# Joining the second transformer layer and its expert network into one program, and moving the first joint from 12 to 16 early steps

**Trace summary.** How to read it: one execution, slowest core, us unless ns; L and a number is a source line. 1 busy time by engine, 2 the same in 40 slices (tenths; PEclk the granted TensorE clock), 3 DMA queues, 4 the chain that set the end, 5 groups by cost and what they waited for, 6 DMA issues and landing times. The chain is left out here.

```text
span 810.5 us, 27740 instructions
## 1 busy us (share of the span) xinstructions
PE 711.9 (88%) x8810; PEld 579.8 (72%) x8811; DVE 485.2 (60%) x1966; ACT 481.7 (59%) x969; POOL 432.2 (53%) x407
## 2 busy tenths in 40 slices
PE   1599999978889999999688999987259999999995
PEld 1266666666778888888535778876138888888885
DVE  4479999887645555555334467676525555555552
ACT  0488866646556666666345878652046666666662
POOL 0656766567846465555541115557714655565555
PEclk9999999989999999999987999999579999999998
DMA  6234211112434333333120002212312433333331
GB/s 179 69 88 133 85 47 45 47 55 81 87 45 50 45 47 45 48 44 46 19 104 3 4 17 57 58 58 69 91 42 40 51 45 45 45 48 47 45 47 14
DMA packets 67409, 45.29 MB, mean 56 GB/s; under 512 B 9984, under 2 KB 61056, under 8 KB 67328
## 3 DMA queue, kind: packets, MB, share of 16 engines
q0 software_dynamic: 24544, 17.20, 15.2%
q1 hardware_dynamic: 42208, 26.69, 12.3%
q10 hardware_dynamic: 576, 0.27, 0.1%
HBM read 21.18 MB, written 23.86 MB: 56 GB/s over the span
## 5 line engine op out<-in xcount | busy, mean ns | idle before, releaser
L2156 POOL DMA_INDIRECT out<-moe_b_out,moe_b_place x71 | 110.0, 1549 | 105.3 <-issue 48.2
L489 POOL DMA_INDIRECT kept<-la_moe_out,la_moe_place x71 | 110.9, 1562 | 82.9 <-issue 35.9
L526 PE MATMUL wide<-wgu,la_moe_hi 128*128 x284 | 96.0, 420 | 3.2 <-DVE la_moe_lo L622 1.9
L2189 PE MATMUL wide<-wgu,moe_b_hi 128*128 x284 | 94.7, 414 | 0.0
L1569 POOL DMA_INDIRECT routed<-stream,lb_place x64 | 63.2, 987 | 38.4 <-issue 15.4
L848 POOL DMA_INDIRECT routed<-stream,la_place x64 | 62.9, 982 | 31.1 <-issue 16.4
L544 PE MATMUL wide<-wd,la_xT 128*128 x568 | 76.8, 279 | 1.9 <-DVE la_moe_out L649 1.1
L2323 DVE TENSOR_TENSOR moe_b_hid<-wide,moe_b_glow 128x512 f32<-128x512 f32 x71 | 49.1, 691 | 48.8 <-PE wide L2189 47.6
L657 DVE TENSOR_TENSOR la_kz<-wide,la_kz 128x512 f32<-128x512 f32 x71 | 49.1, 691 | 48.4 <-PE wide L526 45.1
L2205 PE MATMUL wide<-wd,moe_b_hidT 128*128 x568 | 75.4, 276 | 1.4 <-DVE moe_b_out L2311 1.1
L544 PEld LDWEIGHTS wide<-wd,la_xT 128*128 128x128 f32 x568 | 69.8, 194 | 3.3 <-issue 3.1
(11 more groups left out here) (313 smaller groups left out, 1640.2 us busy)
## 6 DMA issues: line engine op xcount, KB each, us to landing
la_moe_rows<-routed SPq DMA_DIRECT2D x71, 67.0 KB, 1.8
moe_b_rows<-routed SPq DMA_DIRECT2D x71, 67.0 KB, 1.8
la_stage<-in_wg SPq DMA_DIRECT2D x8, 256.0 KB, 2.7
la_stage<-in_wu SPq DMA_DIRECT2D x8, 256.0 KB, 3.5
wd<-in_wd SPq DMA_DIRECT2D x8, 256.0 KB, 3.8
kept<-stream SPq DMA_DIRECT2D x8, 256.0 KB, 2.8
lb_kept<-kept SPq DMA_DIRECT2D x8, 256.0 KB
out<-stream SPq DMA_DIRECT2D x32, 64.0 KB
```

Source lines behind the costliest of these rows:

```text
L489: pool.indirect_dma_start(total[:, :], bass.IndirectOffsetOnAxis(ap=place[v][:, 0:1], axis=0), out[v][:, :], None, bounds_check=TOKENS - 1 ...
L526: last = nc.tensor.matmul(ps[:, :], x[u][:, :], w(j, part), start=i == 0, stop=i == 2)
L2156: pool.indirect_dma_start(total[:, :], bass.IndirectOffsetOnAxis(ap=place[v][:, 0:1], axis=0), out[v][:, :], None, bounds_check=TOKENS - 1 ...
L2189: last = nc.tensor.matmul(ps[u][:, :], x[u][:, :], w(j, part), start=i == 0, stop=i == 2)
```

**Old kernel.**

| | us |
|---|---|
| median of 3 runs (lowest, highest) | 816.07 (814.42, 816.24) |
| the profiled execution's own time | 812.34 |
| its span, first to last instruction | 810.5 |
| PE busy | 711.9 (88%) |
| DVE / ACT / POOL busy | 485.2 / 481.7 / 432.2 |
| mean granted TensorE clock | 0.955 of full speed |

**Computes.**

```python
x = x + attn_a(layernorm(x))   # blocks of 64 positions, 16 heads of 8 channels
x = x + ffn(layernorm(x))
x = x + attn_b(layernorm(x))   # over the 16 sequences at each position, with a toroidal bias
x = x + ffn(layernorm(x))

def ffn(x):                    # 8 experts, the 2 best of each token
    logits = flat_x @ Wr
    top_vals, top_idx = top_k(logits, 2)
    rw = softmax(top_vals)
    h = silu(x @ Wg[e]) * (x @ Wu[e])          # 128 -> 512, for each expert e
    eo = h @ Wd[e] / sqrt(12)                  # 512 -> 128
    return sum over the two experts of rw * eo
```

**Change tried.**

`experts` and `make_table` are deleted. `second_layer` now uses `joined_experts(k, d, 1, ...)`, `first_steps` and `last_steps`, as the first layer does, with PSUM banks and SBUF tiles of its own choice, and `AHEAD` is 16 for both layers. The SP, POOL, PE, DVE and ACT streams get the early steps between the last quads' pieces:

```diff
-AHEAD = 12
+AHEAD = 16
```

```diff
-    PASSES = (STEPS - AHEAD) // 4 - (STEPS - AHEAD) % 4 // 3
+    PASSES = (STEPS - AHEAD) // 4
+    spare_g, spare_u, spare_x, spare_y = ((4, 7, 6, 5), (4, 5, 6, 7))[layer]
 def up(n, s, e):
-        if 1 <= s <= AHEAD:
+        if 1 <= s < AHEAD:
             glowing.before(pe, n, 1)
             hidden.before(pe, n, 1)
 def pe_rest(pe):
+        low.wait(pe, AHEAD - 1)
+        glowing.wait(pe, AHEAD - 1)
+        hidden.wait(pe, AHEAD - 1)
         turn(AHEAD, AHEAD)
```

SP of `second_layer` (the writes of the base output are `store`; four of the eight tails were on ACT's queue):

```diff
+            for c in range(QUADS - 2):
+                store(c)
+            sp.wait_ge(first_sem, FIRST_PARTS)
+            sp.wait_ge(sent_first, 16 * TOPK * BATCH * COUNTED)
+            for n in range(4):
+                m.sp_step(n, n)
+            store(QUADS - 2)
+            m.sp_step(4, 4)
+            store(QUADS - 1)
+            for n in range(5, 8):
+                m.sp_step(n, n)
+            sp.wait_ge(table_sem, 1)
+            for n in range(8, AHEAD):
+                tail(n - 8)
+                m.sp_step(n, n)
+            sp.wait_ge(table_sem, LAST_PARTS)
+            sp.wait_ge(sent, 16 * TOPK * BATCH * (QUADS - COUNTED))
+            sp.wait_ge(tails, 16 * EXPERTS)
+            m.sp_rest(sp)
```

POOL and PE (the loops over quads end earlier, and what they held for the last quads is written out):

```diff
+            dispatch(24)
+            dispatch(25)
+            root2(QUADS - 1)
+            dispatch(26)
+            dispatch(27)
+            pool.wait_ge(based_first, 16 * BATCH * COUNTED)
+            for n in range(4):
+                m.pool_step(n, n)
+                dispatch(28 + n)
+            for n in range(4, AHEAD - 3):
+                m.pool_step(n, n)
...
+                if c - 3 == COUNTED:
+                    count_first()
...
+            pe.wait_ge(first_sem, FIRST_PARTS)
+            m.pe_start(pe)
+            m.turn(0, 0)
+            turn_back(QUADS - 1)
+            m.turn(1, 1)
+            m.pe_step(0, 0)
+            route_ranks(QUADS - 2)
+            map_out(QUADS - 1)
+            m.pe_step(1, 1)
+            turn_x2(QUADS - 1)
+            m.pe_step(2, 2)
+            route_logits(QUADS - 1)
+            m.pe_step(3, 3)
+            (total count) ; route_ranks(QUADS - 1)
+            for n in range(4, AHEAD):
+                m.pe_step(n, n)
+            pe.wait_ge(table_sem, LAST_PARTS)
+            m.pe_rest(pe)
```

DVE puts the nine parts of `first_steps` between the pieces of pass 8, then mixes the pieces of quads 5 to 7 with the steps 0 to 3 and the twelve parts of `last_steps` with steps 3 to 7:

```diff
+            m.halve(0, 0)
+            route(QUADS - 2)
+            m.halve(1, 1)
+            scale_gap(QUADS - 2)
+            m.dve_first(0, 0)
+            spot_ranks(QUADS - 2)
+            weigh(QUADS - 2)
+            find_places(QUADS - 2)
+            add_map(QUADS - 1)
+            m.dve_behind(0)
+            m.dve_first(1, 1)
+            count(QUADS - 2)
+            measure2(QUADS - 1)
+            m.dve_behind(1)
+            m.dve_first(2, 2)
+            take(QUADS - 1)
+            route(QUADS - 1)
```

More of the change, by code:

```diff
@@ L139, in allocate, with sem @@
     k.clearing = set()
-    def sem(name):
-        num = next(n for n in nc.free_semaphores if n not in k.clearing)
+    def sem(name, late=False):
+        num = next(n for n in nc.free_semaphores if late or n not in k.clearing)
         k.used.append(nc.alloc_semaphore(name, num=num))
@@ L504, in turn @@
         normed.wait(pe, n)
-        low.before(pe, n, 1 if 1 <= s <= AHEAD else 2)
+        low.before(pe, n, 1 if 1 <= s < AHEAD else 2)
         nc.tensor.transpose(psX(s), rows[s % 4][:, 0:D], k.ident).then_inc(turned.sem, 1)
@@ L794, in _ @@
                 m.sp_step(n, n)
[L795 removed]
+            for e in range(AHEAD - 8, EXPERTS):
                 tail(e)
@@ new lines, in _ @@
+            first_steps(k, dve, r, psP[1], 5)
+            count(QUADS - 4)
+            first_steps(k, dve, r, psP[1], 6)
+            divide(QUADS - 2, 1)
+            first_steps(k, dve, r, psP[1], 7)
+            take(QUADS - 3)
+            first_steps(k, dve, r, psP[1], 8)
+            route(QUADS - 3)
+            scale_gap(QUADS - 3)
+            m.dve_start(dve)
+            spot_ranks(QUADS - 3)
+            weigh(QUADS - 3)
+            find_places(QUADS - 3)
+            add_map(QUADS - 2)
@@ new lines, in _ @@
+            divide(QUADS - 1, 0)
+            measure2(QUADS - 2)
+            count(QUADS - 3)
+            divide(QUADS - 1, 1)
+            take(QUADS - 2)
+            m.halve(0, 0)
[9 more added lines that the diff above has]
+            m.dve_first(1, 1)
@@ new lines, in _ @@
+            for part in range(1, 4):
+                last_steps(k, dve, r, psP[1], part)
+            m.dve_behind(4)
+            m.dve_first(5, 5)
+            for part in range(4, 7):
+                last_steps(k, dve, r, psP[1], part)
+            m.dve_behind(5)
+            m.dve_first(6, 6)
+            for part in range(7, 9):
+                last_steps(k, dve, r, psP[1], part)
+            m.dve_behind(6)
+            m.dve_first(7, 7)
+            for part in range(9, LAST_PARTS):
+                last_steps(k, dve, r, psP[1], part)
@@ L1985, in _ @@
+            m.dve_behind(7)
+            for n in range(8, AHEAD - 1):
+                m.dve_first(n, n)
+                m.dve_behind(n)
+            m.dve_first(AHEAD - 1, AHEAD - 1)
+            m.dve_rest(dve)
         @block.scalar
@@ L2333, in finish @@
+            m.act_behind(3)
+            for n in range(4, AHEAD - 1):
+                m.act_glow(n, n)
+                m.act_behind(n)
+            m.act_glow(AHEAD - 1, AHEAD - 1)
+            m.act_rest(act)
 def finish(k):
@@ L2343, in build @@
         k = allocate(nc, ctx)
-        stages = [(setup,), (first_layer,), (second_layer,), (experts, 1)]
-        for stage, *half in stages:
-            stage(k, d, *half)
+        stages = [setup, first_layer, second_layer]
+        for stage in stages:
+            stage(k, d)
             finish(k)
```

326 lines of the change are left out of this document (80 added, 246 removed).

**Outcome.** Faster: a run takes 2.7% less time than it did.

The changed kernel took 793.29 us (median of 4 runs, 790.77 to 794.55), the kernel before 815.25 (4 runs, 813.14 to 816.24): ratio 0.973, interval 0.970 to 0.976, or 22.0 us less. The forecast was 789.9 with 784.5 to 797, 26.2 us less. The profiled execution took 792.8 us; its span is 791.0, 19.5 less than before (the profiled execution of the kernel before, 812.34, lay 2.9 us under its median).

What follows compares the result with a forecast made beforehand. PE bounds the kernel, with time to be had only at the seams; gains of 23.1 us (second) and 3.1 us (first) sum to 26.2, taking the 816.07 median to 789.9, range 784.5 to 797.

Steps and rivals of the forecast that it cites:

- `up` 0: Second seam: first expert matmuls start at 566.5, from 563.44 plus 0.6 us for first-table parts and 2.48 from `turn` 0.
- `up` 0 to 8: Second seam, steps mixed with quad 7's pieces: 29.4 us, as at the first seam, bounds 22.7 and 36.
- better hidden: Rival, chance 0.08: PE runs ahead of the forecast pace until POOL's limit, with shorter joints; 3 us gained, 787.
- `up` 8 to 15: Second seam: seven steady steps of 2.833 us, 19.8 us, with PE last and POOL only about 1 us behind.
- the landing rule: Scatters land 3.9 us after their start; `up` n+8 can't start until 1.5 us after scatter n has landed.
- Joint, `up` 15 to 16: At step 16: 3.0 us from the end of `up` 15 to `up` 16, bounds 1.4 and 7.1, no DMA last.
- half clock: Rival, chance 0.12: PE runs at 1.2 GHz through the second seam's interleave, costing 4 us: 794.
- Sum: Second seam's total: `up` 16 starts at 620.3 instead of 643.5, a gain of 23.1 us.
- First seam: First layer, steps 12 to 15 run before the joint: `up` 16 at 236.9 against 240.00, gain 3.1 us, between 0 and 5.
- Table loads: ACT's early steps: three loads instead of one, inside the 29.4 us; the skill's drain would add up to 2.8 us.
- Moved queues: Four tails move to SP's queue and eight stores precede row loads: costed at nothing, at most one late row, about 2 us.
- POOL's limit: Rival, chance 0.14: POOL takes over as scatters wait for the landing before, about 5 us lost: 795.

Runs made afterwards that it cites:

- more_out: The changed kernel with three extra buffers for the scaled rows of steps 8 to 10; 788.88 us, 0.964 of the kernel before.
- the repeat: The same text as the changed kernel, run again with nothing changed; 792.52 us, 0.967 of the kernel before.
- no_joint: The changed kernel without the special order of `normalise`, `halve` and `turn` at step 16, in both layers; 787.32 us, 0.963 of the kernel before.
- pool_order: The changed kernel with POOL's last dispatches placed later, six of them one by one behind scatters 2 to 7; 797.20 us, 0.973 of the kernel before.

**Why the prediction was right, and where it was off.**

The direction, the time within 3.4 us and the place of the gain were right. The steps of the forecast for the second seam, each as forecast and then as measured (us):

- *`up` 0*: 4.0 after the start of quad 6's logits; 2.7. The 0.6 us counted for the parts of the first table don't show, and from `turn` 0 to `up` 0 it took 1.9, not 2.48.
- *`up` 0 to 8*: 29.4; 27.8. The rival "better hidden" is visible in this term.
- *`up` 8 to 15*: 19.8; 21.8. Here the prediction failed in a size: POOL was said to stay last but one by about 1 us. Scatter 0 at 584.48 and scatter 4 at 602.53 were within 1.7 us of the forecast (scatter 4 came 38.2 us after quad 6's logits, forecast 38.4) and the landing rule held, but with PE 1.3 + 1.6 us ahead of the forecast pace at `up` 8, the 1 us of margin was gone. Of the fast start, 2 us were given back, mostly at step 12. more_out showed the cause. A wait of `give` over 1 us at the second seam (here 2.92) was the sign that the prediction itself named for this.
- *Joint, `up` 15 to 16*: 4.6; 5.4, without a DMA as its releaser, as forecast. *`up` 16 to 17*: 2.8; 4.3, the clock; half clock was a rival only for the interleave, where the stretch of 37 us had 0.95.
- *Sum* (gain): 23.1; 21.8. Measured less forecast, the stretches are off by -1.3, -1.6, +2.0, +0.8 and +1.4: they largely cancel, and that the sum comes so near is in part luck. In the repeat, without the low clock, it is 22.9.

*First seam*: forecast 3.1, measured 0.0 in stretch A. The limit set by scatter 4 was named and 0.7 us too short (`up` 8 to 12 13.7 us, not 13.0). The larger miss is the joint, 6.2 us and not 4.6, and 0.7 us of low clock behind it. The step that failed is the joint, put near the low end of its bounds because the DMA wait goes: that wait did go, but what was left of the order, with `hid` 15 and the hand-overs, took 3.7 us from the end of `up` 15 to `up` 16 at the second seam and 4.5 at the first (0.8 of it the clock, by the repeat), not 3.0, and no_joint showed that none of it was needed. The measured 0.0 was in the range given for this gain, at its end; in the repeat A gave 1.3.

*Table loads*: at the second seam the load still takes 1.28 us and silu starts 0.02 us behind it (568.19, 569.49), so the drain of about 1.38 us that "ScalarE: Activation LUTs" in the Trainium skill adds (section "What ACT_TABLE_LOAD costs") doesn't show here either.

*Clock*: at half clock the first pair of `up` 0 took 1.16 us, at full clock 0.72. "TensorE: Matmul & The Clock Gate" in the Trainium skill (section "What's actually happening") has work after idleness begin at the lower level; of the joints here, with equal idle times, some did so and some not.

*Moved queues*: one late row (`normalise` 5 waited 1.4 us for its DMA behind a store), hidden, as costed.

*Rivals*: POOL's limit was real, but 2 us and passing, not the pace of the stage: steady steps remained 2.83 to 2.84 us and one scatter in a few waited for the landing of the one before.

**What to carry to other kernels.**

When two stages are joined, ask of every part of an older joint which wait it was made for; when the early work grows enough that the wait is gone, take the special order out again. Here the two belong together: in A and B, taking the order out was worth 6.1 us with 16 early steps and 0.9 with 12, and the four steps were worth 5.5 us with the order and 10.7 without. A producer queue that is predicted to stay ahead by only 1 us should be priced as if it were last. For a buffer that is held until a DMA lands, three more buffers gained 0.6 and 1.5 us here, and reordering the queue lost time: instructions between two dependent DMAs were hiding the landing.

**What the hardware showed.**

- An indirect scatter's buffer was free again 3.6 us after its start at the second seam and 4.1 at the first, of which POOL is busy 1.6. Among the early steps two dependent scatters started 4.2 to 4.7 us apart with none or one dispatch between them (pool_order) and 4.4 to 4.8 with two (pool_order and the changed kernel); behind the last dispatch, with none, it was 4.2. So the dispatches between them are nearly free.
- Idle times of 1.09 and 0.4 us, 1 us apart, were at some joints followed by matmuls at 1.2 GHz and at others, in an execution of the same text, not. Such a spell cost about 1.5 us from `up` 15 to `up` 17.
- Two executions of one text differed by 3.0 us in the 320 us between the seams, and `turn` 0 came anywhere within 5 us over all kernels, in parts that no edit touched. So edits worth 1 to 3 us had to be read from the stretch that they change, not from the medians.
